# Products of a constant on TensorE, placed in its waits at stage ends, in the scan, the norm and the prologues of two attentions

## The edit

A new helper issues n matmuls of a resident constant (the first layer's projection weight, 384 columns wide) into a PSUM bank whose contents nobody needs at that point. Calls of it are put at the end of every closing (six before the last turn, six behind it), before the first product of the closing whose down weight is cut late, in three places of the scan mixer, in a new TensorE part of the norm, and throughout the prologue of the uncapped attention. There the row maxima are also made chunk by chunk with two products behind each. No other computation is changed.

```diff
--- before.py
+++ after.py
@@ -87,9 +87,23 @@
         self.eng.wait_ge(self.sem, self.n)
 
 
+class Busy:
+
+
+
+    def __init__(self, nc, w):
+        self.nc, self.w = nc, w
+
+    def __call__(self, bank, n):
+        w = self.w
+        for _ in range(n):
+            self.nc.tensor.matmul(bank[:, 0:w.shape[2]], w[:, 0, 0:P], w[:, 1, :], start=True, stop=True,
+                                  skip_group_check=True)
+
+
 class Core:
 
-
+    busy = None
 
     def __init__(self, nc):
         self.nc, self.sems = nc, []
@@ -276,7 +290,16 @@
             links(eng.tensor_tensor(q4[:, a:e], q4[:, a:e],
                                     R[:, a:e, :].unsqueeze(3).broadcast_to([P, e - a, nh, D]), ALU.mult))
 
+        spare = c.enter_context(psum(nc, name + "_spare", [P, CH], F32))
         with nc.Block() as block:
+            @block.tensor
+            def _(pe):
+                core.busy(spare, 12)
+                pe.wait_ge(ss_done, 1)
+                core.busy(spare, 54)
+                pe.wait_ge(scaled, 1)
+                core.busy(spare, 9)
+
             @block.vector
             def _(dve):
                 link_ = Links(dve, link)
@@ -623,17 +646,23 @@
                                                    identf[:, :])
                     last.then_inc(o_turned, 1)
 
+                core.busy(Sp[1], 18)
                 if not kper:
                     pe.wait_ge(k_stacked, 1)
                     for j in range(NSUB):
                         turn(Ks[:, 0], j, j)
+                        core.busy(Sp[1], 3)
                 for u in range(AHEAD):
-                    turn_part(0, u, 0)
-                    turn_part(0, u, 1)
-                    if kx and u == 1:
+                    if u:
+                        core.busy(Sp[1], 16)
+                    for x in range(2):
+                        turn_part(0, u, x)
+                        core.busy(Sp[1], 3)
+                    if u == 1:
                         turn_maxima(0, 0)
-                    if kx and u < 2:
-                        maxima(0, u, range(NC))
+                    for x in range(NC if u < 2 else 0):
+                        maxima(0, u, [x])
+                        core.busy(Sp[1], 2)
                 pe.wait_ge(ones_set, 2 if cap else KT.shape[1])
 
                 def head(i, u, n):
@@ -1421,6 +1450,8 @@
                         mms = ([(identf[:, :], X[:, t, :], (0, C))] if light else []) + list(product(t, j))
                         for m, (lhsT, rhs, cols) in enumerate(mms):
                             if front and t == 0:
+                                if m == 0 and front.late:
+                                    core.busy(full[0][0], 18)
                                 front.wait_weights(pe, m)
                             last = nc.tensor.matmul(ps[n % NB][:, cols[0]:cols[1]], lhsT, rhs, start=(m == 0),
                                                     stop=(m == len(mms) - 1), skip_group_check=True)
@@ -1432,7 +1463,10 @@
                         turn(t - LAG)
                 if out is None:
                     for t in range(NT - LAG, NT):
+                        if t == NT - 1:
+                            core.busy(full[0][NT % NB], 6)
                         turn(t)
+                    core.busy(full[0][NT % NB], 6)
 
             @block.vector
             def _(dve):
@@ -1634,7 +1668,8 @@
     w_cut, joined, conv, made, spd, da, vl, al = (
         S("w_cut"), S("joined"), S("conv"), S("made"), S("softplus"), S("decay"), S("v"), S("a"))
     with ExitStack() as c:
-        ps = [c.enter_context(psum(nc, f"{name}_ps{i}", [SS, CH], F32)) for i in range(8)]
+        banks = [c.enter_context(psum(nc, f"{name}_ps{i}", [P, CH], F32)) for i in range(8)]
+        ps = [b[0:SS, :] for b in banks]
 
         def sb(n):
             return c.enter_context(sbuf(nc, f"{name}_{n}", [SS, CH], F32))
@@ -1649,6 +1684,7 @@
 
             @block.tensor
             def _(pe):
+                core.busy(banks[7], 14)
                 pe.wait_ge(w_cut, 2)
                 for h in range(NCH):
                     for w in range(3):
@@ -1658,12 +1694,15 @@
                             last = nc.tensor.matmul(ps[4 * h + w][:, :], v, x, start=(i == 0),
                                                     stop=(i == len(mms) - 1))
                     last.then_inc(made, 1)
+                core.busy(banks[3], 38)
                 pe.wait_ge(conv, KC)
                 for h in range(NCH):
                     for k in range(KC):
                         last = nc.tensor.matmul(ps[4 * h + 3][:, :], W1IN[:, k, :], XC[:, k, h * CH:(h + 1) * CH],
                                                 start=(k == 0), stop=(k == KC - 1))
                     last.then_inc(made, 1)
+                pe.wait_ge(spd, 1)
+                core.busy(banks[0], 46)
 
             @block.vector
             def _(dve):
@@ -1953,6 +1992,7 @@
                    for n, s in SCRATCH.items() for x in "hl"}
         for n, s in TERN.items():
             scratch[n] = nc.dram_tensor(f"tern_{n}", s, F32, kind="Internal").ap()
+        Core.busy = Busy(nc, WH["w0qkv"])
         scratch["gates"] = nc.dram_tensor("gates", [NE, T], F32, kind="Internal").ap()
         x_loaded = [ctx.enter_context(nc.semaphore(f"x_loaded{i}")) for i in range(NCH)]
         front_consts = (ident, W["identf"], negk)
```

## The computation

```python
x = _layernorm(x + _L0_attn_ref(x, ...), axis=-1)   # capped attention, 16 heads of 16
x = _layernorm(x + _L0_ffn_ref(x, ...), axis=-1)    # ternary weights, gelu
x = _layernorm(x + _L1_attn_ref(x, ...), axis=-1)   # causal conv, selective scan of 64 states
x = _layernorm(x + _L1_ffn_ref(x, ...), axis=-1)    # silu(x Wg) * (x Wu), then Wd
x = _layernorm(x + _L2_attn_ref(x, ...), axis=-1)   # retention in chunks, 8 heads
x = _layernorm(x + _L2_ffn_ref(x, ...), axis=-1)    # causal softmax attention, 16 heads of 16
x = _layernorm(x + _L3_attn_ref(x, ...), axis=-1)   # rmsnorm + rope, 8 heads of 32, one k and v
x = _layernorm(x + _L3_ffn_ref(x, ...), axis=-1)    # shared expert + top 2 of 8 experts
return x
```

## Where the time went without the edit

| | before |
|---|---|
| median of 3 runs | 4141.84 us (4125.39 to 4143.47) |
| the profiled execution, its own time | 4133.78 us |
| its span in the profile | 4132.1 us |
| mean granted TensorE clock | 0.905 |
| PE busy | 3420.0 us (83%) |
| DVE busy | 2386.5 us (58%) |
| ACT busy | 1946.7 us (47%) |
| POOL busy | 966.9 us (23%) |

### Its profile

One profiled execution on the slowest core, in us unless ns is written; L12 is line 12 of the kernel. 1 busy time (PEld: TensorE's weight loads), 2 busy tenths in 40 slices (PEclk: granted clock), 3 DMA queues, 4 the chain that ended last, 5 costly groups with the idle time before them and its releaser, 6 DMA issues. The chain is left out here.

```text
span 4132.1 us, 80690 instructions
## 1 busy us (share of the span) xinstructions
PE 3420.0 (83%) x30440; PEld 2488.5 (60%) x30546; DVE 2386.5 (58%) x5545; ACT 1946.7 (47%) x3116; POOL 966.9 (23%) x1695
## 2 busy tenths in 40 slices
PE   5788888788978878778897797878899789786998
PEld 3457555566655755556665574555676557554676
DVE  6464586654436458665543645866544365585656
ACT  5942355344664326534466432653456642364421
POOL 4302132313210213221321021422232001142222
PEclk8989999799987989979998898998999889898999
DMA  4410001002211000100221100010021110001012
GB/s 169 167 75 6 1 2 49 7 1 70 67 48 61 6 1 2 54 1 1 70 68 48 62 6 1 2 54 1 2 92 50 42 62 6 1 2 44 1 55 97
DMA packets 55173, 160.31 MB, mean 39 GB/s; under 512 B 8054, under 2 KB 9848, under 8 KB 51736
## 3 DMA queue, kind: packets, MB, share of 16 engines
q1 hardware_dynamic: 54808, 155.41, 10.6%
HBM read 132.71 MB, written 22.68 MB: 38 GB/s over the span
## 5 line engine op out<-in xcount | busy, mean ns | idle before, releaser
L759 DVE TENSOR_REDUCE a_MX<-a_S 128x1 f32<-128x512 f32 (+2 forms) x864 | 445.8, 551 | 78.0 <-PE a_S L576 59.7
L703 ACT ACTIVATE a_P<-a_S 128x1024 f32<-128x1024 f32 (+1 forms) x360 | 333.8, 939 | 298.9 <-PE a_S L549 298.8
L572 PE MATMUL a_S<-a_KT,a_QT 96*128 96x512 bf16 (+2 forms) x864 | 303.7, 363 | 64.1 <-DVE a_MX L759 54.1
L1303 ACT ACTIVATE next_a_P<-next_bank 128x1024 f32<-128x1024 f32 (+1 forms) x240 | 225.3, 939 | 237.9 <-PE next_bank L1231 196.9
L549 PE MATMUL a_S<-a_QT,a_KT 99*128 99x128 bf16 (+6 forms) x1680 | 291.2, 281 | 3.8 <-ACT a_P L703 2.6
L2711 POOL TENSOR_TENSOR h_hl<-h_g,h_hh 128x512 fp32r<-128x512 f32 (+1 forms) x102 | 131.0, 1285 | 456.1 <-DVE h_hh L119 456.1
L1310 ACT ACTIVATE next_a_P<-next_a_P 128x1024 f32<-128x1024 f32 (+1 forms) x240 | 231.4, 966 | 0.0
L612 PE MATMUL a_O<-a_P,a_Vh 128*32 128x128 f32 (+1 forms) x5184 | 224.5, 276 | 3.2 <-POOL a_P L313 1.2
L313 POOL TENSOR_SCALAR_AFFINE_SELECT a_P<-a_P 128x128 f32<-128x128 f32 (+2 forms) x360 | 126.5, 363 | 376.9 <-ACT a_P L703 355.9
L572 PEld LDWEIGHTS a_S<-a_KT,a_QT 96*128 96x128 bf16 x864 | 85.9, 100 | 184.7 <-DVE a_MX L759 139.5
L1255 PE MATMUL next_bank<-next_a_P,next_a_Vh 128*32 128x128 f32 x3456 | 152.0, 292 | 54.2 <-ACT next_a_P L1310 38.2
(11 more groups left out here) (1145 smaller groups left out, 9996.9 us busy)
## 6 DMA issues: line engine op xcount, KB each, us to landing
h_shares<-gates SPq DMA_DIRECT2D x48, 256.0 KB, 4.4
f3uph<-cut_wup_h SPq DMA_DIRECT2D x12, 768.0 KB, 5.8
f3upl<-cut_wup_l SPq DMA_DIRECT2D x12, 768.0 KB, 7.3
f_w0f<-tern_w0f SPq DMA_DIRECT2D x6, 1024.0 KB, 6.8
f3dnh<-cut_wdn_h SPq DMA_DIRECT2D x15, 384.0 KB, 3.3
f3dnl<-cut_wdn_l SPq DMA_DIRECT2D x15, 384.0 KB, 3.9
X<-in_x SPq DMA_DIRECT2D x8, 512.0 KB, 3.6
out_tokens<-X SPq DMA_DIRECT2D x8, 512.0 KB, 2.6
```

What stands on the lines that cost most here:

```text
L572: last = nc.tensor.matmul(dst, QT[0:ROWS, u, 0, qb * P:(qb + 1) * P], KT[0:ROWS, u if kper else 0, 0, a * P:e * P], start=True, stop=(e <= ...
L703: nc.scalar.activation(Pb[(u * NS + s) % NPB][:, 0:w], src[:, 0:w], ACT.Exp, scale=50.0 if cap else scale).then_inc(exp_done, 1)
L759: nc.vector.tensor_reduce(MX[:, qb, (a // 4):(a // 4) + 1], S1[(u * NC + ci) % 2][:, 0:(e - a) * P], AX.X, ALU.max).then_inc(mx_taken, 1)
L1303: nc.scalar.activation(self.Pb[g % self.NPB][:, 0:w], self.Sp[g % 2][:, 0:w], ACT.Tanh, scale=0.25 / 50.0).then_inc(self.tanh_done, 1)
```

## Timing with the edit

Faster: a run takes 0.5% less time than it did.

The changed kernel took 4116.34 us, the median of 18 runs (4110.13 to 4121.37), against 4139.9 us for the kernel before. The ratio is 0.995, with a 95% interval of 0.9937 to 0.9963: about 24 us, or 0.5%, faster. Three of the 18 runs of the kernel before took 4601 to 7901 us and are not in the ratio; the median of the other 15 is 4137.9 us, by which the gain is 22 us. The forecast was 4075 us.

The account below looks back on a forecast made before the run. TensorE work after waits was taken to run at 1.2 GHz, bounding the closing behind the scan, with VectorE mostly bounding the prologues. Net per batch 4.5 + 9 + 1.5 + 2.5 = 17.5 us, four times 70 us: 4075 us, range 4035 to 4120.

Parts of the forecast that it names:

- the closing behind the scan: After the scan mixer: 29 us of low-clock TensorE work a batch halves to about 16; 7.5 us counted as mean gain.
- the two prologues: Start of both uncapped attentions, mostly bounded by VectorE's reductions: 4.5 us gained each, 9 together a batch.
- the late down weight: Closing whose down weight is cut late: a gain of 1.5 us a batch.
- the starts of the next stages: Stages behind the seven closings: they begin at the high clock, which gives back 8 us a batch.
- Ends of closings: Seven closings: six products (1.05 us) between last two turns cost some 0.8 us each, 5.5 us a batch.
- The 38 products in the scan: Scan mixer: 6.6 us of products against a 0.70 us wait; about 3 us of loss a batch after slack.
- The 46 in the scan: Scan mixer: 46 products (8 us) fit into the 8.65 us wait.
- the 54 in the norm: Norm: no term in the sum; named only among products overrunning their waits in the 4220 us case.
- The price of one product: Each added 384-column product: 0.175 us at the high clock, twice that at the low clock.
- The strongest way to the other side: Clock still falls in waits, products 0.35 us each, overruns some 25 us a batch against 5 gained: 4220 us; slower: 0.08.

## Looking back

### Why the prediction was right in direction and wrong in size

The forecast was 4075 us, 67 us faster, and the kernel became 24 us faster. The main cause of the small gain is that products put outside TensorE's waits, or outlasting them, gave back most of what the higher clock earned. With the products of the closings put one turn earlier, the 38 in front of the scan's last projection left out, 38 instead of 46 behind it and 44 instead of 54 in the norm, the kernel took 4064.6 us against 4116.3 us: 52 us came back. The traces say the same from the other side: stretches that became shorter add up to 81 us, stretches that became longer to 63 us.

The forecast had seen such losses. Over four batches its terms are 104 us of gains (30 for the closing behind the scan, 36 for the two prologues, 6 for the late down weight, 32 for the starts of the next stages) and 34 us of losses. So of the 52 us by which the traces fall short of its sum, 23 are gains that did not come and 29 are losses that it put too low or at nothing. Two steps failed. On the side of the gains, the closing behind the scan was sized as if TensorE alone bounded it, and the second attention's prologue, held by VectorE, was put at 4.5 us a batch and gave 2.1. On the side of the losses, the products behind the scan's last projection and in the norm were taken to fit.

- **The closing behind the scan earned 14 us and not 30: the largest miss.** The prediction halved its TensorE time at the low clock, from 29 to 16 us. At the full clock it still takes 23.9 us, of 32.1 us where it had been wholly at the low clock. That was so in the second batch alone; in the other three the granted clock had been 0.75 to 0.77 and the stage had taken 25.2 to 25.8 us. TensorE there waits 0.65 to 0.87 us for ScalarE's normalised tile in four of the eight tiles. A stage that is bound by TensorE at half clock is bound by the next engine at full clock.

```profile
293.80:318.00 24.20, 22.05 (x80) 13.16 (x80) 15.58 (x46) 9.14 (x24) 0.00 (x0) 0.75 0.33 130
1315.50:1342.00 26.50, 26.50 (x71) 16.09 (x71) 13.82 (x37) 7.21 (x18) 0.00 (x0) 0.50 0.30 119
```

```profile
1324.59 0.56 ACT L1524 ACTIVATE X<-c_ps,c_nm,c_rs 128x256 f32<-128x256 f32 x1
...
1325.20 0.44 PE L1420 MATMUL c_tp<-s_identf,X 128*128 128x128 f32 x2 [0.70 <-ACT X L1524]
...
1327.99 0.44 PE L1420 MATMUL c_tp<-s_identf,X 128*128 128x128 f32 x2 [0.65 <-ACT X L1524]
```

  The first two are windows of the kernel before in the first and second batch (length, busy TensorE, weight loads, VectorE, ScalarE, GpSimd, granted clock, DMA). The others are rows of the changed kernel's timeline in that closing, ScalarE's normalisation and TensorE's transposes with the idle time before them.
- **The two prologues earned 24 us and not 36.** By the trace the first uncapped attention gained 16 us, near the 18 us counted, and the second 8.5 us of 18; in the second one VectorE is busy 17.9 of 25 us before and 18.4 after. That they earn it by themselves is not shown: with the products in the prologues alone the kernel took 4132.4 us against 4135.7 us before, no gain that the measurement shows, and the first 18 products of the second prologue then began at the low clock (5.70 us instead of 3.36).
- **The late down weight** was counted at 6 us. With the six products of the closings moved one turn earlier, the closing that it opens is 1.3 us shorter than before over four batches, so it earned little; no run had these 18 products alone.
- **Ends of closings: place and price right at the high clock.** The prediction said that the wait of 1.91 us lies before the last but one turn and that six products between it and the last turn cost 0.8 us, 22 us in all. In 20 of 28 closings the last turn came 0.87 us later. In the other eight the clock was low right behind the wait, and it came 1.3 to 1.9 us later: 29.5 us in all. Moving these six one turn earlier, with nothing else changed, saved 34 us. The other six, behind the last turn, cost little: the experts' stage begins 0.30 us after them, but with them in place and the clock high the closing before it took 18.6 us, where it had taken 18.4 in three batches before.
- **The 38 products in the scan: right.** The prediction counted 3 us a batch, 12 us in all, for 6.6 us of products in a wait of 0.70 us. With them alone left out the kernel took 4096.4 us, 20 us less, but in its trace the scan is only 12.6 us shorter; the rest lies in stages that the edit leaves alone.
- **The 46 in the scan and the 54 in the norm were said to fit, or not counted.** They outlasted VectorE's work. The closing began 1.65 us behind VectorE's last step of the scan instead of 0.54, 1.1 us in every batch (4.4 us), and the norm became 4.7 us longer in all. The 46 had been fitted into a wait of 8.65 us; once the projection in front ran at the high clock VectorE had 6.8 us of work left behind it.
- **Starts of the next stages: right.** 32 us were counted; the stretches behind the closings (two feed-forward parts, retention, two projections and the experts) became 36 us shorter.
- **The price of one product was right**: 38 of them took 6.75 us, one every 0.173 us, where 0.175 was taken.
- **The strongest way to the other side** (clock still low in the waits, 4220 us) came true only at single places: 247 us of 4114 us were still at 1.2 GHz, against 785 us before.

### What to carry to other kernels

Filler work on an engine that takes its work in order costs its full length from the moment the wait it fills is over. Put it in front of the instruction that waits, not behind it, and size it by the wait that will be there once the work in front runs at the full clock. Price it at the low clock where the traces show that the clock can fall there. Before a saving is put down to the edited stage, compare the other stages of the two traces too: when the 38 products in the scan were left out, 10 of the 22 us that the trace became shorter lay elsewhere. Count the low-clock time that is on the path, not the mean clock: here 540 us less of it were worth 24 us at first and 69 us once the filler was off the path, and a stage gains only until the next engine binds it.

### What the runs showed of the hardware that was not expected

- Where a fast stretch ended in a wait of 1.9 to 2.1 us, what came next was sometimes at the low clock: the six products at the end of the closing behind the first feed-forward part took 2.24 us behind a wait of 1.91 us in the second batch. Behind 0.86 us, with six products in front of that wait, they took 1.29 us. The scan's last projection took 3.65 us in one kernel and 5.35 us in another behind nearly the same wait (2.08 and 2.07 us). In the second case the granted clock was still 1.00 in the wait and fell 1.4 us behind it. So the length of one wait does not tell alone whether the clock falls; what else it goes by was not tried.
- The closing behind the scan took 25.2 to 25.8 us in three batches and 32.1 us in the second one before; with products in the prologues alone it was the third batch that took 32.1 us. With products through the whole chain it took 23.6 to 23.9 us in all four, and the times of the changed kernel lie closer together: 4110 to 4121 us in 18 runs, against 4125 to 4146 us in 13 runs of the kernel before beside the experiments.
